# Attention: where the weighted sums of a key tile stand between the score pairs of the next

**Trace summary.** One profiled execution on the slowest core, in us unless ns is written; L12 is line 12 of the kernel. 1 busy time (PEld: TensorE's weight loads), 2 busy tenths in 40 slices (PEclk: granted clock), 3 DMA queues, 4 the chain that ended last, 5 costly groups with the idle time before them and its releaser, 6 DMA issues. The chain is left out here.

```text
span 2880.8 us, 44554 instructions
## 1 busy us (share of the span) xinstructions
PE 2463.8 (86%) x15815; PEld 1887.0 (66%) x15815; DVE 1714.8 (60%) x3579; ACT 1346.1 (47%) x2718; POOL 1088.1 (38%) x989
## 2 busy tenths in 40 slices
PE   4967888988988986796979989888968998898798
PEld 4855545544544544685867777677758887776687
DVE  7556754755745734655454997979835544545443
ACT  3424345344444444342226886768644444433232
POOL 2642101101102101452223663636446666757232
PEclk9987999999999996898989999999979999999899
DMA  4242000000000003223010000000033233323200
GB/s 160 80 123 67 16 9 15 19 16 9 18 9 14 5 1 108 69 82 109 30 38 8 1 1 8 1 8 1 8 110 89 83 90 94 98 83 99 88 1 30
DMA packets 77332, 136.58 MB, mean 47 GB/s; under 512 B 25792, under 2 KB 47256, under 8 KB 75968
## 3 DMA queue, kind: packets, MB, share of 16 engines
q0 software_dynamic: 26336, 73.01, 8.5%
q1 hardware_dynamic: 50784, 60.72, 6.6%
HBM read 112.48 MB, written 20.81 MB: 46 GB/s over the span
## 5 line engine op out<-in xcount | busy, mean ns | idle before, releaser
L1442 ACT ACTIVATE PT<-ps 128x512 f32<-128x512 f32 (+3 forms) x640 | 302.9, 535 | 416.4 <-PE ps L1199 415.9
L2304 POOL DMA_INDIRECT KV<-kv_scratch,sidx x384 | 369.2, 962 | 213.9 <-issue 132.8
L35 PE MATMUL ps<-KIh,qih 128*128 128x512 f32 (+2 forms) x640 | 247.8, 387 | 50.5 <-DVE Isc L1888 40.8
L1319 DVE TENSOR_REDUCE xn<-ps 128x1 f32<-128x512 f32 x384 | 238.2, 682 | 70.7 <-PE ps L1184 70.7
L1948 POOL TENSOR_TENSOR part_sum<-part_sum,rlp 128x1024 f32<-128x1024 f32 (+7 forms) x120 | 210.6, 1755 | 86.6 <-ACT rlp L1774 85.4
L36 PE MATMUL ps<-KIl,qih 128*128 128x512 f32 (+2 forms) x640 | 239.4, 374 | 0.0
L1888 DVE SCALAR_TENSOR_TENSOR Isc<-ps,iw,Isc 128x1024 f32<-128x1024 f32 (+7 forms) x216 | 208.6, 966 | 51.7 <-ACT ps L1798 46.1
L37 PE MATMUL ps<-KIh,qil 128*128 128x512 f32 (+2 forms) x640 | 238.5, 373 | 0.0
L1798 ACT ACTIVATE ps<-ps,iwa 128x1024 f32<-128x1024 f32 (+7 forms) x240 | 198.2, 858 | 47.3 <-PE ps L37 46.6
L2226 ACT ACTIVATE sP<-sP,snm 128x128 f32<-128x128 f32 (+2 forms) x256 | 110.4, 432 | 232.5 <-DVE snm L2289 229.4
L35 PEld LDWEIGHTS ps<-KIh,qih 128*128 128x128 f32 x640 | 123.6, 193 | 96.0 <-issue 74.6
(11 more groups left out here) (356 smaller groups left out, 6763.1 us busy)
## 6 DMA issues: line engine op xcount, KB each, us to landing
cs<-in_rope SPq DMA_DIRECT2D x20, 512.0 KB, 4.1
ycomb<-y_rows SPq DMA_DIRECT2D x16, 512.0 KB, 4.9
w1raw<-in_w SPq DMA_DIRECT2D x14, 512.0 KB, 6.7
KV<-kv_scratch,sidx POOLq DMA_INDIRECT x384
xn_rows<-xnr SPq DMA_DIRECT2D x8, 512.0 KB, 4.9
w2raw<-in_w SPq DMA_DIRECT2D x14, 256.0 KB, 7.0
wir<-in_wi SPq DMA_DIRECT2D x1, 2176.0 KB, 7.8
X<-in_x SPq DMA_DIRECT2D x1, 2048.0 KB, 8.3
```

The source lines that it names most:

```text
L35: pe.matmul(out, lhs[0], rhs[0], start=start, stop=False)
L1319: v.tensor_reduce(mp[:, row, s:s + 1], o, AX_X, ALU.max).then_inc(a_free, 1)
L1442: s.activation(PT[:, rnd % 2, hh, lo:CH], ps[:, BANK[kind, u, j, r, hh % 2], lo:CH], ACT.Exp, scale=SCALE).then_inc(a_exp, 1)
L2304: g.indirect_dma_start(KV[:, BG * (k % RB) + m, :], None, a["kv_scratch"], bass.IndirectOffsetOnAxis(sidx[:, t % 2, at:at + 1], 0)).then_i ...
```

**Old kernel.**

- median of 3 runs: 2878.74 us (2876.38 to 2880.06)
- profiled execution: 2882.55 us, its span 2880.8 us
- TensorE matmul busy: 2463.8 us, 86%
- TensorE weight load busy: 1887.0 us, 66%
- VectorE busy: 1714.8 us, 60%
- ScalarE busy: 1346.1 us, 47%
- GpSimd busy: 1088.1 us, 38%
- weighted sums ("A"), first and last matmul start: 285.2 and 1101.7 us

**Computes.**

```python
scores = (jnp.einsum('bhtd,bhsd->bhts', q, k) + jnp.einsum('bhtd,bsd->bhts', qr, kr)) * scale
causal = jnp.tril(jnp.ones((t, t), dtype=bool))
scores = jnp.where(causal[None, None], scores, jnp.float32(-jnp.inf))
attn = jax.nn.softmax(scores, axis=-1)
out = jnp.einsum('bhts,bhsd->bhtd', attn, v)
out = out.transpose(0, 2, 1, 3).reshape(b, t, d)
return out @ Wo
```

**Patch.** In `attend`, the second score pair of a key tile is yielded directly behind the first, and the weighted sums of the tile before come behind both. All engines follow the same list. Nothing else is changed; how `blend` places the preparation among the steps, and which bank of the ring a step has, follows from the list.

```diff
             for j in range(CT * (c + 1)):
                 yield "S", u, j, 0
+                yield "S", u, j, 1
                 if j >= 1:
                     yield "A", u, j - 1, 0
                 elif u >= 1:
                     yield "A", u - 1, CT * ((u - 1) % NCH + 1) - 1, 0
-                yield "S", u, j, 1
                 if j == 0 and u >= 1:
                     yield "L", u - 1, 0, 0
                     yield "D", u - 1, 0, 0
```

**Forecast.** TensorE in its program order was taken to set the pace of the attention, with VectorE close behind. Terms: 40 + 5 - 12 = 33 us, so 2878.7 - 33 = 2846 us, range 2828 to 2869.

**Outcome.** Faster: a run takes 1.2% less time than it did.

| | before | changed kernel |
|---|---|---|
| median | 2877.56 us (2873.49 to 2880.06) | 2841.53 us (2837.81 to 2847.10) |
| ratio | | 0.9878, 95% interval 0.9855 to 0.9900 |
| span of the profiled execution | 2880.8 us | 2842.7 us |
| first to last weighted sums | 285.2 to 1101.7, 816.5 us | 282.7 to 1062.0, 779.3 us |
| what follows them | 1779.1 us | 1780.7 us |

What follows compares the result with a forecast made beforehand.

Steps and rivals of the forecast that it cites:

- The removed waits: TensorE's idle times in front of the weighted sums go: 40.3 us, 30.5 for the exponentials and 9.7 for the copy.
- The weight load of the sums can then run under the scores: On TensorE, the sums' weights load while score matmuls run; perhaps 5 us, an estimate.
- Given back: Before scores and maxima in mixed tiles, TensorE arrives earlier and waits 10 to 15 us more, mostly for VectorE's banks.
- VectorE close behind: In attention's denser stretches VectorE is busy 74%, TensorE 89%; VectorE nearly sets the pace where next unit's maxima are mixed in.
- the way to a slower time: In attention, bank waits and exponentials held back by the later copy return larger waits: 2890 us; slower had chance 0.05.

**Why the prediction was right.**

I forecast 2846 us, in a range of 2828 to 2869, from the idle time in front of the weighted sums. Measured: 2841.5 us against 2877.6. The main cause is the one named: TensorE works in program order, and with only one score pair (about 0.9 us) between a tile's last scores and its weighted sums it arrived before ScalarE had made the exponentials. It stood idle there for 40.3 us over the attention; with two pairs between, for 0.7 us. The attention became 37.2 us shorter.

- **The removed waits, forecast 40.3 us: 39.6 us.** The link between this idle time and the end was tested in both directions. With no pair between, the idle time grew by 96.8 us and the attention by 96.0. With an exponential of 0.59 us repeated in each tile, the old order lost 55 us and the new one at most some 8. With three pairs between there was nothing more to gain (2844.7 us).
- **"The weight load of the sums can then run under the scores", forecast 5 us: 5.7 us came out of TensorE's busy time.** In unmixed tiles the start of the sums moved from 0.63 us (1051.32 to 1051.95) to 0.32 us (1020.33 to 1020.65) behind the start of the last score matmul, 0.31 us, and 0.24 of it is in the idle column: 0.07 us of overlap in each such tile. Over the 74 waits of before that would be some 5 us, an estimate. But the forecast took its 5 us from no row, and the total doesn't bear it out: with the preparation pinned in place and only the sums moved, the same waits were gone and the busy time fell by 1.8 us (725.2). So that 5 and 5.7 agree may be luck, and this term is not shown. The Trainium skill, in "TensorE: Matmul & The Clock Gate", Part 2, says that TensorE pulls only weight loads ahead and keeps matmuls in program order. The trace of before agrees: while the sums waited until 1051.95 us, the score pair behind them, which needed nothing of them, stayed put and started at 1052.95.
- **Given back, forecast 10 to 15 us: smaller.** Idle time before scores and maxima grew by 5.0 and 3.9 us. Over all of TensorE's waits in the attention that the waits view names, the idle time fell from 85.1 to 52.7 us, 32.4 us, so of 39.6 removed only 7 came back. Nor was it all of the kind forecast: waits for VectorE to free banks before scores and maxima rose by 4.1 us (31.6 to 35.7), and nearly as much, 3.8 us, is a longer wait of a unit's first scores for the transferred row of maxima. This term was too large, and it is the main reason why the forecast was 4 us too slow.
- **VectorE close behind: right, and it was the next limit.** Cutting the row maxima into steps of two banks brought some 34 us more (2803.5 us against a before of 2873.1). But it did not turn the removed waits into new ones, as the way to a slower time would have had it; none of TensorE's idle time before the scores is put down to ScalarE, though the two pairs now ask for their banks side by side.
- **The place of the preparation** also shifts with the edit. With the preparation pinned where it was and only the sums moved, the kernel took 2840.2 us, so the gain owes nothing measurable to it.

What the prediction did not see: the waits are not owned by single tiles. With only diagonal tiles moved the kernel gained 23.4 us, with only the others 25.0, together 48 for a change worth 36. The times alone leave this excess at the edge of the noise; in the idle time before the sums it is plain (28.0 and 19.6 us removed, of 40.3). At the border a moved sum stands in front of an unmoved one and covers its wait, so either half takes away the border's part.

**What to carry to other kernels.**

In an engine that works in program order, compare the time from the last producer step to the consumer with the latency of the engine in between (here two exponentials of 0.53 us and, on the diagonal, a cut of 0.64 us), and put in just that much independent work: one step too few cost 36 us, two too few 124, one too many bought nothing. The idle column in front of the consumer was a fair measure of the gain here (39.6 us for 36, and 96.8 for 89 in the other direction), but not everywhere: with the longer exponential it grew by 39.5 us and the time by 55. When that idle time is gone, look for steps that claim many buffers of a ring at once: spreading them was worth about as much again.

**What the runs showed of the hardware.**

TensorE's busy time in a profile is no fixed cost. The same matmuls in the attention took 735.4 us of busy time with no pair between, 727.0 before, 721.4 changed, 725.2 with the preparation pinned and 703.0 with cut maxima, at a mean granted clock of 0.97 to 0.99. A hundredth of the clock is some 7 us of that, an estimate, so only the last step is clearly more than the clock could make. In an unmixed tile a wait shows as 0.24 us in the idle column and moved the sums by 0.31 us, so an idle row can understate what a wait costs; whether that explains the totals is open. The Trainium skill, in "Perfetto Trace Analysis", Identifying the Most-Contended Engine, says that matmul busy share is not a good measure of how close a kernel is to its limit. The traces agree in this: at a share of 93% in the attention (721.4 of 779.3 us) cutting the maxima still took 33 us off, more than half of it out of the busy time itself.
